# Layers and experts of a fused token and text kernel: order of TensorE's work, place of small work, and the scale of the experts' rows

**Profile.** One profiled execution on the slowest core, in us unless ns is written; L12 is line 12 of the kernel. 1 busy time (PEld: TensorE's weight loads), 2 busy tenths in 40 slices (PEclk: granted clock), 3 DMA queues, 4 the chain that ended last, 5 costly groups with the idle time before them and its releaser, 6 DMA issues.

```text
span 218.8 us, 3582 instructions; the slowest of 8 cores (218.1 to 218.8 us)
## 1 busy us (share of the span) xinstructions
PE 184.2 (84%) x1182; PEld 162.4 (74%) x1182; DVE 142.1 (65%) x321; ACT 114.7 (52%) x297; POOL 128.5 (59%) x211
## 2 busy tenths in 40 slices
PE   0055379889995988999999999898799999999993
PEld 0044279888995876798898898787688888788882
DVE  0899999988994666458459658387734734734502
ACT  2999676979854459888688685633210010010000
POOL 3866879999982349989989989725140050050000
PEclk9999659999999999999999999999999999999999
DMA  2796000000000740319544000000002001001102
GB/s 83 186 306 211 1 1 3 0 0 3 0 0 0 269 132 1 95 42 279 182 125 140 0 3 1 0 3 1 0 0 98 0 0 72 27 0 48 48 0 96
DMA packets 4385, 13.45 MB, mean 61 GB/s; under 512 B 912, under 2 KB 1296, under 8 KB 4112
## 3 DMA queue, kind: packets, MB, share of 16 engines
q1 hardware_dynamic: 4368, 13.24, 19.4%
HBM read 11.14 MB, written 2.10 MB: 61 GB/s over the span
## 4 chain that ended last, share of the span: by engine, by line
PE 46%; POOL 9%; issue 5%; DVE 4%; ACT 3%; POOLq 0%; DVEq 0%; ACTq 0%
PE banks L1515 24%; PE banks L1475 5%; PE banks L1487 4%; POOL rotation_products L105 3%; POOL l_rstd L1013 3%; PE banks L1546 2%; PE banks L1445 2%; PE banks L1428 2%; PE banks L1424 2%; PE banks L1532 2%; PE banks L1453 1%; ACT squares L1300 1%; PE banks L1544 1%; POOL wf L1018 1%; DVE xn L1099 1%
## 5 line engine op out<-in xcount | busy, mean ns | idle before, releaser
L737 PE MATMUL k_ps<-xs,ys 128*128 128x128 f32 (+1 forms) x256 | 32.3, 288 | 5.1 <-POOL ys L382 4.1
L1515 PE MATMUL banks<-wf,x_hi 128*128 128x512 f32 x128 | 36.3, 400 | 0.0
L737 PEld LDWEIGHTS k_ps<-xs,ys 128*128 128x128 f32 x256 | 31.5, 205 | 5.9 <-issue 5.7
L1515 PEld LDWEIGHTS banks<-wf,x_hi 128*128 128x128 f32 x128 | 23.2, 189 | 5.0
L1031 POOL TENSOR_TENSOR r_rstd<-r_ve,minus_half 128x1 f32<-128x1 f32 x4 | 2.2, 552 | 33.5 <-DVE r_ve L1200 33.5
L1515 PE MATMUL banks<-wf,x_lo 128*128 128x512 f32 x64 | 20.8, 395 | 0.0
L382 POOL TENSOR_TENSOR ys<-w_im,n 128x512 f32<-128x512 f32 x16 | 17.2, 1079 | 0.6
L1018 POOL TENSOR_TENSOR wf<-wf_raw,wf 128x472 fp32r<-128x472 f32 x14 | 17.2, 1252 | 0.5 <-POOL rot L108 0.5
L1331 ACT ACTIVATE s<-banks,b_sb 128x256 f32<-128x256 f32 x32 | 14.2, 475 | 4.5 <-PE banks L1475 4.5
L1475 PE MATMUL banks<-y2l,w 128*128 128x256 f32 x64 | 15.8, 389 | 0.8 <-ACT y2l L1322 0.4
L1300 ACT ACTIVATE squares<-banks,eps_part 128x128 f32<-128x128 f32 x36 | 13.0, 366 | 6.3 <-PE banks L1487 2.6
(11 more groups left out here) (214 smaller groups left out, 448.4 us busy)
## 6 DMA issues: line engine op xcount, KB each, us to landing
wf_raw<-in_experts SPq DMA_DIRECT2D x6, 708.0 KB, 4.7
out<-row SPq DMA_DIRECT2D x8, 256.0 KB, 2.3
w_raw<-in_experts SPq DMA_DIRECT2D x2, 708.0 KB, 4.6
row<-in_txt SPq DMA_DIRECT2D x2, 512.0 KB, 7.3
w<-in_w_t SPq DMA_DIRECT2D x1, 1024.0 KB, 10.2
w_raw<-in_w_n SPq DMA_DIRECT2D x1, 1024.0 KB, 12.4
kT<-in_row_bias SPq DMA_DIRECT2D x2, 512.0 KB, 6.7
win_sb<-in_win_n SPq DMA_DIRECT2D x1, 512.0 KB, 5.0
```

Of the source, the lines that this page charges most:

```text
L737: mm = pe.matmul(to, y[:, r, part, h:h + 2].rearrange("p h b c -> p (h b c)"), x[:, r, h:h + heads].rearrange("p h b a -> p (h b a)"), sta ...
L1515: mm = pe.matmul(dst[:, half(h)], x, w, start=(start and k == 0), stop=(stop and k == 2))
```

**Timings so far.**

| | before |
|---|---|
| time, median of 3 runs | 220.9 us (220.57 to 221.51) |
| the profiled execution's own time | 220.6 us |
| its span on the slowest core (core 2) | 218.8 us |
| spans of the 8 cores | 218.1 to 218.8 us |
| mean granted clock of PE, all cores | 0.968 to 0.977 |
| busy share PE, PE weight load, DVE, ACT, POOL | 84, 74, 65, 52, 59% |
| layers and the way into the experts, 72.0 to 150.0 us | 78.0 us |
| slot 0, 150.0 to 167.1 us: PE busy | 15.88 of 17.10 us |
| slot 1, 167.1 to 183.9 us: PE busy | 16.80 of 16.80 us |
| slot 2, 183.9 to 200.7 us: PE busy | 16.80 of 16.80 us |
| `z_lo` on DVE, 128x128, at 140.75 us and at 142.03 us | 0.29 us and 1.62 us |

**Reference program.**

```python
h = concatenate([tok(...), txt], axis=1)
h = h + attn(layernorm(h))          # 1024 -> 128, 4 layers, 128 -> 1024
h = h + ffn(layernorm(h))

def layer(h):                       # x4, DIM 128, DFF 512
    y = silu(layernorm(h) * l1w + l1b)
    h = h + sconv(y) * scl          # the mixer: a linear recurrence along the sequence
    y = layernorm(h) * l2w + l2b
    return h + silu(y @ w1.T + b1) @ w2.T + b2
# after the layers: layernorm(h) @ Wout.T + bout

def ffn(x):                         # x: layernorm of a row of 1024
    weights, selected = top_k(x @ gate_w.T, 2)
    w_full = sum(one_hot(selected) * softmax(weights)[..., None], axis=2)
    low = einsum('bsd,erd->ebsr', x, lora_A)
    return x @ base_w.T + base_b + 2 * einsum('ebsr,eor,bse->bso', low, lora_B, w_full)
```

**Patch.**

- PE, even steps: all of `back` comes after `center_mix` (before: half ahead of it). Odd steps: `state_before_mix` comes after `back`. `keep_clock` in steps 3 to 7 has 6 matmuls, not 8.
- DVE splits its piece of weights at the end of even steps, not ahead of the mixer.
- POOL makes the rotations from 8 to 32 in the stage before the layers, and the rest in steps 0 to 2 instead of 0 to 4. Three of the four additions of the row bias (128x1024) move behind the layers; the first bias is loaded earlier.
- The experts' input is no longer normalized. The row's mean is subtracted in `residual`: it comes from three sums made by ACT in steps 2 and 7 and behind the loop (mean of the bias, mean of Wout's columns, high and low part), from a matmul one column wide for each tile (`level_ps`), and from the moments of the stage before. PE transposes the row itself; the factor 1/std is applied to the gap of the two best gates and in the last sum. `row_normal` (DVE) falls away; ACT adds the mean back (`level_back`, 128x1024) before POOL adds the second bias.
- PE behind the layers: `turn_rows(0)` is cut in halves around `back(7)`, ahead of `output(1)`, and the `keep_clock` there falls away. In slot 0 `turn_low` comes after two pieces of base matmuls (chunks 2 and 3) instead of one.

```diff
@@ stage before the layers, POOL
             row_rstd(0, slice(0, BATCH))
+            double(pool, step, rot, rotation_products, slice(EARLY_LAYERS, DEPTH), EARLY, SEQ // 8)
             row_rstd(1, slice(BATCH, BATCH + 1))
@@ layers_and_experts, POOL
-            def row_part(t):
+            def row_scale(t):
                 pool.wait_ge(r_ve_made, t + 1)
...
+                pool.tensor_tensor(r_rstd[:, t:t + 1], r_ve[:], minus_half[:, 0:1], ALU.pow).then_inc(r_rstd_made, 1)
+
+            def row_bias(t):
+                if t == 0:
+                    pool.wait_ge(bias_in[1], 16)
+                pool.wait_ge(row_level_made, t + 1)
                 pool.tensor_tensor(row[:, t], row[:, t], bias[:, 1], ALU.add).then_inc(h2_b_made, 1)
 
             def slot(t, p, after):
+                if t == 0:
+                    biased_row(TILES - 1)
                 if after > 0:
-                    row_part(t + 1)
+                    row_scale(t + 1)
+                    row_bias(t + 1)
...
-            late = {0: [(slice(EARLY_LAYERS, DEPTH), EARLY, 16), (slice(EARLY_LAYERS, DEPTH), 16, 32)],
-                    1: [(slice(EARLY_LAYERS, DEPTH), 32, 64), (slice(1, 2), 64, SEQ)],
-                    2: [(slice(2, DEPTH), 64, 128)],
-                    3: [(slice(2, 3), 128, SEQ)],
-                    4: [(slice(3, 4), 128, SEQ)]}
+            late = {0: [(slice(EARLY_LAYERS, DEPTH), SEQ // 8, SEQ // 4), (slice(1, 2), SEQ // 4, SEQ)],
+                    1: [(slice(2, DEPTH), SEQ // 4, SEQ // 2), (slice(2, 3), SEQ // 2, SEQ)],
+                    2: [(slice(3, 4), SEQ // 2, SEQ)]}
...
-            pool.wait_ge(z_lo_made, 1)
-            biased_row(TILES - 1)
-            row_part(0)
+            pool.wait_ge(z_lo_made, 2)
+            biased_row(1)
+            row_scale(0)
             row_rstd(0, UNITS + 1)
+            biased_row(2)
+            row_bias(0)
             slots(pool, slot)
@@ DVE
+                dve.wait_ge(r_rstd_made, t + 1)
+                dve.scalar_tensor_tensor(gap[:], top[:, 1:2], top[:, 0:1], r_rstd[:, t:t + 1], ALU.subtract, ALU.mult).then_inc(gate_steps, 1)
...
+            def row_level(t):
...
+                dve.scalar_tensor_tensor(level[:, t:t + 1], level_ps, bias_mean, mv[:, at, 0:1], ALU.add, ALU.add).then_inc(level_made, 1)
...
-                    dve.tensor_tensor(row[:, t, half(h)], y_ps[:, half(h)], row[:, t, half(h)], ALU.add).then_inc(h2_made, 1)
+                    dve.scalar_tensor_tensor(row[:, t, half(h)], y_ps[:, half(h)], level[:, t:t + 1], row[:, t, half(h)],
+                                             ALU.subtract, ALU.add).then_inc(h2_made, 1)
...
-            def row_normal(t):
-                dve.wait_ge(r_rstd_made, made(t, 1))
-                dve.wait_ge(x_turned, both_free(t))
-                dve.tensor_scalar(xhat[:], row[:, t], r_mv[:, 0:1], r_rstd[:], ALU.subtract, ALU.mult).then_inc(xhat_made, 1)
...
-                if i >= 2:
+                if i >= 2 and not first_leads(i):
                     split_low((i - 1) * GROUP - 1)
...
+                if i >= 2 and first_leads(i):
+                    split_low((i - 1) * GROUP - 1)
...
+            wout_level()
             mixed_low(0)
+            row_level(0)
+            residual(0)
             mixed_low(1)
-            residual(0)
-            row_normal(0)
-            row_low(0, 0)
+            row_stats(0)
+            row_low(0, 0, [0])
+            row_level(1)
+            row_low(0, 0, [1])
             residual(1)
             normalize(0, UNITS + 1)
+            row_stats(1)
             slots(dve, slot)
@@ ACT
+            def bias_sum():
...
+                act.activation(x_hi[:, 0], bias[:, 0], ACT.Copy, scale=1.0 / VOC, accum_out=bias_mean).then_inc(bias_counted, 1)
...
+            def level_back(t):
+                act.wait_ge(x_turned, both_free(t + 1))
+                act.wait_ge(r_counted, HALVES * (t + 1))
+                act.activation(row[:, t], row[:, t], ACT.Identity, bias=level[:, t:t + 1]).then_inc(row_level_made, 1)
...
+                if i == UNITS - 1:
+                    wout_sum(0)
...
+                if i == 2:
+                    bias_sum()
+
+            wout_sum(1)
@@ PE
+                pe.matmul(level_ps, z[:, t % RING], wout_mean, start=True, stop=True).then_inc(level_done, 1)
...
-                base(t, p, [2])
+                early = 3 if t > 0 else 4
+                base(t, p, range(2, early))
                 turn_low(t)
-                base(t, p, [3, 4, 5])
+                base(t, p, range(early, 6))
...
-                    keep_clock(4 if i == 2 else 8, 7)
+                    keep_clock(4 if i == 2 else 6, 7)
...
+                if two is not None and not first_leads(i):
+                    back(two)
                 state_before_mix(one)
-                before = FC // 2 if first_leads(i) else FC
-                if two is not None:
-                    back(two, range(before))
...
                 center_mix(one)
-                if two is not None and before < FC:
-                    back(two, range(before, FC))
+                if two is not None and first_leads(i):
+                    back(two)
...
             output(0)
             hidden(UNITS - 1)
+            turn_rows(0, [0])
             back(UNITS - 1)
+            turn_rows(0, [1])
             output(1)
-            turn_rows(0)
-            keep_clock(2, 6)
             slots(pe, slot)
```

More of the change, by code:

```diff
@@ L177, in build @@
         w2_raw = sb(whole, "w2_raw", [P, DEPTH, DFF])
+        mv = sb(whole, "mv", [P, TILES, 2])
         tokens_and_projection(nc, sb, psum, sem, log_dt, tok_a, tok_c, txt, win_n, bin_, vecs, b1, w1_t, w2_n,
                               hc, row, ident, center, center_sc, minus_half, vec, b1_sb, w1, w2_raw, bin_row, rot, rotation_products,
-                              rate, state0, kT, winc)
+                              rate, state0, kT, winc, mv)
         with ExitStack() as late:
@@ L183, in build @@
             layers_and_experts(nc, sb, psum, sem, experts, row_bias, row, hc, ident, center, center_sc, minus_half, vec, b1_sb,
-                               w1, w2_raw, bin_row, rot, rotation_products, rate, state0, kT, winc, wf, out)
+                               w1, w2_raw, bin_row, rot, rotation_products, rate, state0, kT, winc, mv, wf, out)
 def tokens_and_projection(nc, sb, psum, sem, log_dt, tok_a, tok_c, txt, win_n, bin_, vecs, b1, w1_t, w2_n,
                           hc, row, ident, center, center_sc, minus_half, vec, b1_sb, w1, w2_raw, bin_row, rot, rotation_products,
-                          rate, state0, kT, winc):
+                          rate, state0, kT, winc, mv):
     with ExitStack() as ctx:
@@ L222, in tokens_and_projection @@
         stats = sb(ctx, "stats", [P, TILES, 2, 6])
-        mv = sb(ctx, "mv", [P, TILES, 2])
         var_eps = sb(ctx, "var_eps", [P, TILES])
@@ L797, in layers_and_experts @@
 def layers_and_experts(nc, sb, psum, sem, experts, row_bias, row, hc, ident, center, center_sc, minus_half, vec, b1_sb,
-                       w1, w2_raw, bin_row, rot, rotation_products, rate, state0, kT, winc, wf, out):
+                       w1, w2_raw, bin_row, rot, rotation_products, rate, state0, kT, winc, mv, wf, out):
     with ExitStack() as ctx:
@@ L829, in layers_and_experts @@
         late_stats = buf("late_stats", [P, HALVES, 6])
-        late_mv = buf("late_mv", [P, 2])
+        late_mv = mv[:, LATE_TOKENS]
         late_ve = buf("late_ve", [P, 1])
@@ L839, in layers_and_experts @@
         r_ve = buf("r_ve", [P, 1])
-        r_rstd = buf("r_rstd", [P, 1])
-        xhat = winc[:].rearrange("p c d -> p (c d)")
+        r_rstd = buf("r_rstd", [P, TILES])
+        sums = buf("sums", [P, 4])
+        bias_mean, wout_mean = sums[:, 0:1], sums[:, 3:4]
+        level = buf("level", [P, TILES])
         x_hi = buf("x_hi", [P, RING, VOC], F32R)
@@ L866, in layers_and_experts @@
         low_ps = banks[:, 3, 0:P]
+        level_ps = banks[:, 2, 0:1]
         ag_ps = banks[:, 0, 0:2 * AG].rearrange("p (k n) -> p k n", k=2)
@@ L924, in layers_and_experts @@
         r_rstd_made = sem(ctx, "experts_r_rstd_made")
-        xhat_made = sem(ctx, "experts_xhat_made")
+        bias_counted = sem(ctx, "bias_counted")
+        wout_counted = sem(ctx, "wout_counted")
+        wout_mean_made = sem(ctx, "wout_mean_made")
+        level_done = sem(ctx, "experts_level_done")
+        level_made = sem(ctx, "experts_level_made")
+        row_level_made = sem(ctx, "experts_row_level_made")
         x_turned = sem(ctx, "experts_turned")
@@ L943, in layers_and_experts @@
         x_waited = sem(ctx, "experts_waited")
-        bias_in = sem(ctx, "experts_bias_in")
+        bias_in = [sem(ctx, f"experts_bias_in{k}") for k in range(2)]
         stored = sem(ctx, "stored")
         block = ctx.enter_context(nc.Block())
-        LATE_NEEDED = [0, 4, 6, 7]
+        LATE_NEEDED = [0, 2, 4, 5]
         def halves(i):
@@ L982, in _, with load_bias @@
```

(99 more changed lines are left out.)

**After the run.** Slower: a run takes 1.1% more time than it did.

The changed kernel takes 223.2 us (median of 5 runs, 222.95 to 224.63) against 220.65 us for the kernel before in the same comparison: ratio 1.0113, 95% interval 1.0079 to 1.0147. It is slower by 2.5 us, where 220.2 us was forecast.

A forecast was written before the change was run, and what follows sets the result against it. PE was taken to set the pace, with a few waits between. Layers +0.4, hand-over -1.1, slot 0 -1.2, one-column matmuls +0.3 and stalls +0.9 summed to -0.7 us: 220.2 us, 8 times in 10 between 218.6 and 221.6.

The forecast's parts named there:

- The rotations: Layers, step 0: the doublings hold a power by up to 0.9 us, but step 1 waited as long before; 0.1 us lost.
- The mixer ahead of all of `back` in even steps: Layers: the mixer's result comes early, but the other unit's `back` ends at the same time; no gain.
- The bias sum on ACT: Step 2, between splits and squares: about 1.2 us long, it delays the squares by 0.9 us and PE by 0.5 us.
- Two clock matmuls fewer: Odd steps: six take 0.45 us less than eight, but transposes then wait for `xn`; 0.3 us won, in step 5.
- the Wout sum: Layers, step 7: this sum on ACT costs another 0.2 us.
- Hand-over: Behind the layers: PE's 0.71 us idle before the transposes and 0.45 us of filling after them go; 1.1 us won.
- Slot 0: The moved chunk covers PE's 1.22 us wait for the gate chain: 1.2 us won, 0.9 us taken back for POOL stalls.
- The one-column matmuls: Slots 1 and 2: two such matmuls cost about 0.3 us, and the dropped DVE normalization gives nothing there.
- The sums: Adding up the terms: layers 0.4 us slower, all terms together -0.7 us.
- the slow way: Gate chain: small operations stall on two POOL additions in a row, some 3.5 us; with the sums on ACT, 222.2 us.

**Why the prediction was wrong.**

The forecast was 220.2 us, with 218.6 to 221.6 as its range; the kernel took 223.2 us. The main cause of the slower time is the clock of PE in step 1 of the layers. The change moved doublings of rotations on POOL from step 1 into step 0; PE then idled 2.12 us at the start of step 1 instead of 1.25 us, and on seven of eight cores its granted clock fell from 2.4 to 1.2 GHz for about 3 us. Between two steps the slowest core then took 9.41 us, where the core that kept its clock took 7.73 us: 1.68 us more. The time is that of the slowest core, so one core that keeps its clock is of no use. Putting the rotations back brought 223.2 us down to 221.23 us; filling the idle time with multiplications of the identity, the rotations left as they were, brought 221.57 us; the rotations moved alone, in the kernel before, made 222.79 us out of 220.85. The Trainium skill (TensorE: Matmul & The Clock Gate, What's actually happening) has PE throttled by default and released by activity, at 1.2 and 2.4 GHz; the trace agrees with the two levels, 0.50 and 1.00 of 2.4 GHz.

- **The rotations, put at 0.1 us.** This is the step that failed. The prediction had the doublings "hold a power by up to 0.9 us, but step 1 had as long a wait". The hold was 0.87 us, as said. Two things were wrong behind it. Later waits gave back 0.33 us of it in the next step and 0.15 us in step 3, not nearly all: filling the idle time, with the doublings left where they were, ended 0.34 us above putting them back, not 0.1. And the hold was priced only as a delay of a chain, while the time in which it leaves PE without work was not looked at: 1.25 us of idle time with 0.87 us on top. The kernel's own `keep_clock` calls, in steps 2 to 7 but not in step 1, pointed to that question.
- **The mixer ahead of all of `back` in even steps, put at no gain and no loss.** The mixer's early result gains nothing, but the order also took away what PE did while it waited for the mixer's input. "`back` ends at the same time" was wrong by 0.42 us in each of steps 4 and 6. With the rotations put back the kernel took 221.23 us, and with the old order put back as well 220.43 us. The timeline of before shows it already: in step 6 `conv_im` was written from 127.71 to 128.12 us, and the eight matmuls of `hidden` had ended at 127.26 us, so there were 0.9 us in which PE, without half of `back`, has only the two matmuls of the state.
- **The bias sum on ACT, put at 0.5 us.** Step 2 grew from 8.34 to 8.79 us, as forecast; the squares start right behind the sum in the timeline. No run left the sum out.
- **Two clock matmuls fewer, put at 0.3 us won in step 5; the Wout sum, put at 0.2 us lost in step 7.** Steps 5 and 7 took 7.76 us each before; step 5 won 0.36 us and step 7 won 0.18 us. The 0.18 us between them fit the price of the sum. What was left out is that step 7 gains from the shorter row of clock matmuls too. No run changed either of the two alone.
- **Hand-over, put at 1.1 us won.** Right in mechanism: of the 1.30 us measured, 1.16 us are the idle time ahead of the transposes (0.71) and the clock matmuls behind them (0.45), both gone.
- **Slot 0, put at 1.2 us won less 0.9 us of stalls.** The stall is what was named: a one-column operation on DVE took 1.86 us, where it takes 0.22 us in the other slots, and ended with a POOL addition of 2.39 us. It was undersized: PE's wait, which was to vanish behind 1.4 us more of work, grew from 1.22 to 1.62 us, and slot 0 became 0.29 us longer, where 0.3 us were to be won. One stall was enough for that. The Trainium skill (SBUF — State Buffer, SBUF: two separate sides) tells of one pair of ports that DVE, in an operation with two inputs in SBUF, and GpSimd hold in turn for a whole instruction; the 1.86 us agree. No run took the additions away from slot 0, so that the stall sets its length is read from the trace and not tested.
- **The one-column matmuls, put at 0.3 us in slots 1 and 2.** They cost 0.56 us: the slots went from 16.82 and 16.81 to 17.10 and 17.09 us. The chain has 0.12 us for each of those matmuls, and the matmuls of a slot around them take the rest.
- **The sums.** The terms for the layers add up to 0.5 us and not to the 0.4 us counted, and the slow way, with 3.5 us in place of 0.9, to 222.8 us and not 222.2. Neither explains the miss: the layers took 1.1 us more on the core that kept its clock and 2.8 us more on the slowest.

By runs, the 2.5 us are the clock (1.4 to 1.6: 223.2 less 221.57, or by the ratios of two comparisons), the delay of step 1 (0.3: 221.57 less 221.23), the order (0.8: 221.23 less 220.43) and the rest of the change, which is a gain (0.2 to 0.4: 220.43 against 220.65 or 220.85). The rest, with rotations and order as they were, makes a kernel that is faster by a little, ratio 0.9985 with an interval of 0.9975 to 0.9994. The slow way that the prediction named, two stalls in slot 0 in a row, is not what came: there was one.

What stays open: why some cores keep their clock behind the same idle time, in both kernels that have it. It was one of eight in either profiled execution; by spans and mean clocks it was none to three in the other executions, so the slowest core always paid. In the profiled execution of the changed kernel, cores 0 and 5 also reached the layers late, at 75.2 and 75.6 us to the first `xn`, where all other cores of the kernels before and after come at 73.1 to 74.4; this execution took 224.63 us, the four others 222.95 to 223.34 us. Why was not looked for; it moves the median little.

**What to carry to other kernels.**

When work moves on a helper engine, ask what PE does in the time that it will be held, and add that to the idle time already there: a delay of under 1 us on a chain cost 1.7 us more between two steps because it lengthened a gap of PE. If the cores of a kernel without traffic between them differ by more than before, compare the windows of a slow and a quick core by granted clock and by number of matmuls, as busy time hides it, and test with matmuls that fill the gap. Before a matmul group is moved ahead of another, look at when its input is there: what stood ahead of it may have been free.

**What the runs showed of the hardware.**

After idle times of PE of 2.12 to 2.14 us in step 1 the granted clock fell from 1.00 to 0.50 on 14 of 16 cores (the changed kernel, and the rotations moved alone); after 1.25 to 1.26 us in the same place it fell on none of 24 (the kernel before, and both kernels with the rotations back), and on none of the 8 with the gap filled down to 0.33 to 0.34 us. It then stood at 0.50 for about 3 us and went back to 1.00 while PE worked on. The fall came not in the gap but about 0.1 to 1.6 us after PE was back at work (by windows of the 14 cores). The eight matmuls of `hidden`, 1.97 us at 1.00, took 2.81 to 3.65 us on the 14 cores.

A DVE operation on 128x1 with inputs in SBUF lasted 1.86 us beside a POOL addition over 128x1024 and ended with it; the same operation took 0.22 us in the three slots where no addition ran beside it.
